# Two stores for the edge bias instead of one, and layer results kept by DMA

## What was changed

The high part of the bias is stored on a semaphore of its own (`s_csh`), as soon as it is made, and mid and low on `s_cst`. GpSimd waits for the first ahead of the next high part, and for the second ahead of the next mid part. The copies of x1 and x2 into `x_all` are made by DMAs of SyncE, not by ScalarE, and those who waited for the copies wait for the DMAs. The steps of SyncE are in a new order.

```diff
--- before.py
+++ after.py
@@ -220,7 +220,8 @@
         s_ce = sem("edge_bias_copied")
         s_cs = sem("edge_bias_split_step")
         s_c16 = sem("edge_bias_split")
-        s_cst = sem("edge_bias_kept")
+        s_csh = sem("edge_bias_high_kept")
+        s_cst = sem("edge_bias_rest_kept")
         s_abk = sem("a_and_b_kept")
         s_pturn = sem("gpsimd_turn")
         s_sturn = sem("sync_turn")
@@ -312,22 +313,41 @@
                 sp.dma_start(nb_kept[bass.ds(q * G, G), :, :].rearrange("g k n -> k g n"), nbs[:, :, :])\
                     .then_inc(s_abk, 16)
 
-            def keep_c(q):
+            def keep_c_part(q, k, done):
+                sp.dma_start(c_kept[k, bass.ds(q * G, G), :, :].rearrange("g j l -> j g l"), c16[:, k, :, :])\
+                    .then_inc(done, 16)
+
+            def keep_c_high(q):
+                sp.wait_ge(s_cs, 3 * q + 1)
+                keep_c_part(q, 0, s_csh)
+
+            def keep_c_rest(q):
                 sp.wait_ge(s_c16, q + 1)
-                for k in range(SPLITS):
-                    sp.dma_start(c_kept[k, bass.ds(q * G, G), :, :].rearrange("g j l -> j g l"), c16[:, k, :, :])\
-                        .then_inc(s_cst, 16)
+                for k in range(1, SPLITS):
+                    keep_c_part(q, k, s_cst)
+
+            def keep_x1(q):
+                sp.wait_ge(s_x1, q + 1)
+                sp.dma_start(cols(x_all, q), y0[:, :, :]).then_inc(s_x1k, 16)
+
+            def keep_x2(q):
+                sp.wait_ge(s_x2, q + 1)
+                sp.dma_start(cols(x_all, q), y1[:, :, :]).then_inc(s_x2k, 16)
 
             def step(t, on):
-                if on[1]: kept(t + 1)
-                if on[7]: keep_c(t - 7)
+                if on[7]: keep_c_rest(t - 7)
+                if on[0]: kept(t + 1)
                 if on[3]: for_l2(t - 3)
-                if on[1]: for_xq(t + 1)
+                if on[6]: keep_c_high(t - 6)
+                if on[0]: for_xq(t + 1)
+                if on[1]: keep_x1(t - 1)
                 if on[5]: keep_ab(t - 5)
-                if on[1]: for_adjq(t + 1)
+                if on[0]: for_adjq(t + 1)
+                if on[3]: keep_x2(t - 3)
 
             def within(t):
-                return {1: t + 1 < GROUPS, 3: 0 <= t - 3 < GROUPS, 5: t >= 5, 7: t >= 7}
+                return {0: t + 1 < GROUPS, 1: 0 <= t - 1 < GROUPS, 3: 0 <= t - 3 < GROUPS, 5: t >= 5, 6: t >= 6,
+                        7: t >= 7}
 
             for_xq(0)
             for_adjq(0)
@@ -362,19 +382,24 @@
             sp.wait_ge(s_abk, 32 * (GROUPS - 2))
             for b in range(2):
                 load_ab(b, b)
-            sp.wait_ge(s_cst, 16 * SPLITS * (GROUPS - 4))
+            sp.wait_ge(s_cst, 16 * (SPLITS - 1) * (GROUPS - 4))
+            sp.wait_ge(s_csh, 16 * (GROUPS - 3))
             for c in range(CR):
                 load_c(0, c, True)
             keep_ab(GROUPS - 2)
-            keep_c(GROUPS - 4)
-            keep_c(GROUPS - 3)
-            keep_c(GROUPS - 2)
+            keep_c_rest(GROUPS - 4)
+            keep_c_high(GROUPS - 3)
+            keep_c_rest(GROUPS - 3)
+            keep_c_high(GROUPS - 2)
+            keep_c_rest(GROUPS - 2)
             keep_ab(GROUPS - 1)
-            keep_c(GROUPS - 1)
+            keep_c_high(GROUPS - 1)
+            keep_c_rest(GROUPS - 1)
             for c in range(CR, CHUNKS):
                 load_c(0, c, True)
             sp.wait_ge(s_abk, 32 * GROUPS)
-            sp.wait_ge(s_cst, 16 * SPLITS * GROUPS)
+            sp.wait_ge(s_cst, 16 * (SPLITS - 1) * GROUPS)
+            sp.wait_ge(s_csh, 16 * GROUPS)
             for c in range(CHUNKS):
                 load_c(1, c, False)
             with sp.Fori(1, GRAPHS // 2) as h:
@@ -589,10 +614,6 @@
                                                 scale=lnrs[k][:, 0, g:g + 1])
                 last.then_inc(done, 1)
 
-            def keep(y, q, ready, done):
-                act.wait_ge(ready, q + 1)
-                nc.scalar.activation(cols(x_all, q), y[:, :, :], ACT.Copy).then_inc(done, 1)
-
             def l0_xT(q):
                 act.wait_ge(s_xt, q + 1)
                 act.wait_ge(s_xp, q)
@@ -634,7 +655,7 @@
             def l1_relu(q):
                 act.wait_ge(s_mh, q + 1)
                 act.wait_ge(s_x2t, q)
-                act.wait_ge(s_x2k, q)
+                free(act, s_x2k, 16 * q)
                 nc.scalar.activation(y1[:, :, :], graphs_of(3), ACT.Relu, scale=1.0 - SLOPE).then_inc(s_rl, 1)
 
             def l1_x2T(q):
@@ -692,8 +713,6 @@
                 if on[2]: l1_h(t - 2)
                 if on[0]: l0_proj(t)
                 if on[3]: normalise(1, y1, t - 3, s_x2)
-                if on[3]: keep(y1, t - 3, s_x2, s_x2k)
-                if on[1]: keep(y0, t - 1, s_x1, s_x1k)
                 if on[3]: l1_x2T(t - 3)
                 if on[1]: l0_x1T(t - 1)
                 if on[5]: l3_bias(t - 5)
@@ -791,11 +810,11 @@
 
             def l1_residual(q):
                 pool.wait_ge(s_rl, q + 1)
-                pool.wait_ge(s_x1k, q + 1)
+                pool.wait_ge(s_x1k, 16 * q + 16)
                 nc.gpsimd.tensor_tensor(y1[:, :, :], y1[:, :, :], cols(x_all, q), ALU.add).then_inc(s_xr, 1)
 
             def l2_bias(q):
-                pool.wait_ge(s_x2k, q + 1)
+                pool.wait_ge(s_x2k, 16 * q + 16)
                 pool.wait_ge(s_d2, q)
                 nc.gpsimd.tensor_tensor(x2b[:, :, :], cols(x_all, q),
                                         b2B[:, :].unsqueeze(1).to_broadcast([P, G, P]), ALU.add).then_inc(s_xb, 1)
@@ -804,7 +823,7 @@
 
             def bias_high(q):
                 pool.wait_ge(s_ce, q + 1)
-                free(pool, s_cst, 16 * SPLITS * q)
+                free(pool, s_csh, 16 * q)
                 pool.sem_inc(s_pturn)
                 nc.gpsimd.tensor_copy(c16[:, 0, :, :], crest[:, 0, :, :]).then_inc(s_cs, 1)
                 pool.wait_ge(s_cs, 3 * q + 1)
@@ -813,6 +832,7 @@
 
             def bias_rest(q):
                 pool.wait_ge(s_cs, 3 * q + 2)
+                free(pool, s_cst, 16 * (SPLITS - 1) * q)
                 pool.sem_inc(s_pturn)
                 nc.gpsimd.tensor_copy(c16[:, 1, :, :], crest[:, 1, :, :]).then_inc(s_cs, 1)
                 pool.wait_ge(s_cs, 3 * q + 3)
@@ -968,7 +988,7 @@
             def l0_sum(q):
                 dve.wait_ge(s_ag, q + 1)
                 dve.wait_ge(s_x1t, q)
-                dve.wait_ge(s_x1k, q)
+                free(dve, s_x1k, 16 * q)
                 nc.vector.tensor_tensor(y0[:, :, :], graphs_of(2), per_graph(rdeg), ALU.mult).then_inc(s_d0, 1)
                 dve.wait_ge(s_d0, 3 * q + 1)
                 nc.vector.tensor_tensor(y0[:, :, :], graphs_of(1), y0[:, :, :], ALU.add).then_inc(s_d0, 1)
```

## The program it belongs to

```python
x1 = ln(x  + relu(concat(x, (adj.T @ x) / degree) @ W0.T + b0))
h = x1 @ W1
x2 = ln(x1 + leaky(softmax(leaky(s_i + s_j)) @ h + adj @ h))
x3 = ln(x2 + d_inv_sqrt * (adj + I) @ (d_inv_sqrt * (x2 @ W2)) + b2)
# the fourth layer, for every pair (i, j) of nodes
h = relu(x3 @ eW1[:H] [i] + x3 @ eW1[H:] [j] + e_b1)
y = layernorm(h @ eW2 + e_b2) * gamma + beta
out = ln(x3 + sum_j adj[i, j] * y[i, j])
```

## Where the time went without the edit

| | us |
|---|---|
| median of 3 runs | 3032.64 |
| lowest, highest | 3024.51, 3070.53 |
| profiled execution, its own time | 3027.22 |
| its span | 3025.4 |
| ScalarE busy | 2786.7 (92%) |
| GpSimd busy | 2734.8 (90%) |
| TensorE matmul busy | 2629.1 (87%) |
| VectorE busy | 2573.6 (85%) |

### One profiled run, no edit

One profiled execution on the slowest core, in us unless ns is written; L12 is line 12 of the kernel. 1 busy time (PEld: TensorE's weight loads), 2 busy tenths in 40 slices (PEclk: granted clock), 3 DMA queues, 4 the chain that ended last, 5 costly groups with the idle time before them and its releaser, 6 DMA issues.

```text
span 3025.4 us, 98521 instructions
## 1 busy us (share of the span) xinstructions
PE 2629.1 (87%) x19792; PEld 2452.4 (81%) x20130; DVE 2573.6 (85%) x10517; ACT 2786.7 (92%) x18627; POOL 2734.8 (90%) x7515
## 2 busy tenths in 40 slices
PE   5888699888888888889888888888898888888897
PEld 4766488888888888888888888888888888888887
DVE  4877399888888888889888888888898888888898
ACT  3888599999999999999999999999999999999998
POOL 2556599999999999999999999999999999999998
PEclk9999799999999999999999999999999999999999
DMA  3343200000000000000000000000000000000000
GB/s 96 112 125 95 62 6 8 8 8 7 8 9 9 8 9 6 8 9 8 9 8 6 9 8 8 9 6 8 9 8 9 8 6 9 8 8 8 6 8 7
DMA packets 117454, 58.04 MB, mean 19 GB/s; under 512 B 32064, under 2 KB 115520, under 8 KB 117056
## 3 DMA queue, kind: packets, MB, share of 16 engines
q1 hardware_dynamic: 117056, 54.69, 6.6%
HBM read 35.78 MB, written 18.87 MB: 18 GB/s over the span
## 4 chain that ended last, share of the span: by engine, by line
ACT 50%; POOL 29%; issue 10%; PE 7%; DVE 2%; DMA 1%; SPq 0%; POOLq 0%; ACTq 0%; DVEq 0%
ACT junk L717 38%; POOL hid L842 28%; ACT hida L708 6%; PE psum L559 4%; ACT sd L725 2%; ACT y L588 2%; PE psum L400 1%; ACT att L625 1%; DVE acc L1099 1%; PE psum L552 1%; DMA c_kept<-c 0%; PE psum L487 0%; POOL fin L848 0%; PE psum L520 0%; PE psum L433 0%
## 5 line engine op out<-in xcount | busy, mean ns | idle before, releaser
L842 POOL TENSOR_SCALAR hid<-ab 128x128 f32<-128x128 f32 x7168 | 2500.2, 368 | 79.8 <-PE psum L559 77.8
L717 ACT ACTIVATE junk<-psum 128x128 f32<-128x128 f32 x8192 | 2396.8, 615 | 68.5 <-PE psum L559 62.2
L717 ACT ACTIVATION_READ_ACCUMULATOR junk<-psum 128x1 f32 x8192 | 2328.8, 548 | 0.0
L1099 DVE SCALAR_TENSOR_TENSOR acc<-psum,wt,acc 128x128 f32<-128x128 f32 x8064 | 2159.1, 335 | 0.0
L559 PE MATMUL psum<-w2c,hid 128*128 128x128 f32 x14336 | 1960.9, 278 | 215.4 <-DVE acc L1099 162.8
L559 PEld LDWEIGHTS psum<-w2c,hid 128*128 128x128 f32 x14336 | 1963.4, 195 | 66.4
L552 PE MATMUL psum<-cb,ones 128*128 128x512 bf16 x1727 | 667.5, 386 | 82.1 <-DVE acc L1099 59.9
L708 ACT ACTIVATE hida<-ab 128x128 f32<-128x128 f32 x1024 | 525.8, 737 | 0.0
L552 PEld LDWEIGHTS psum<-cb,ones 128*128 128x128 bf16 x2048 | 200.8, 98 | 353.9 <-DVE acc L1099 334.2
L1071 DVE RECIPROCAL rs<-sd 128x16 f32<-128x16 f32 x512 | 129.7, 253 | 320.1 <-ACT sd L725 317.0
L725 ACT ACTIVATE sd<-ss,eps_c 128x16 f32<-128x16 f32 x512 | 311.5, 608 | 43.0 <-issue 43.0
(11 more groups left out here) (124 smaller groups left out, 1217.5 us busy)
## 6 DMA issues: line engine op xcount, KB each, us to landing
cb<-c_kept SPq DMA_DIRECT2D x512, 10.5 KB
c_kept<-c SPq DMA_DIRECT2D x48, 128.0 KB, 3.1
xq<-in_x_dram SPq DMA_DIRECT2D x16, 256.0 KB, 2.8
adjq<-in_adj_dram SPq DMA_DIRECT2D x16, 256.0 KB, 2.9
x_all<-in_x_dram SPq DMA_DIRECT2D x16, 256.0 KB, 3.4
adj_all<-in_adj_dram SPq DMA_DIRECT2D x16, 256.0 KB, 3.8
adjr<-in_adj_dram SPq DMA_DIRECT2D x16, 256.0 KB, 2.8
a_kept<-ats SPq DMA_DIRECT2D x16, 256.0 KB, 2.4
```

Of the source, the lines that this page charges most:

```text
L717: last = nc.scalar.activation(junk[:, slot * J + m, :], z_of(c, m), ACT.Square, accum_out=ss[:, slot, m:m + 1])
L842: last = nc.gpsimd.tensor_scalar(hid[:, h % HR, m, :], ab[:, buf, 0, :], BIG, ab[:, buf, 1, j:j + 1], ALU.min, ALU.max)
L1099: nc.vector.scalar_tensor_tensor(out=a, in0=z_of(c, m), scalar=wt[:, slot, m:m + 1], in1=before, op0=ALU.mult, op1=ALU.add).then_inc(s_acc, 1)
```

## On the chip

Slower: a run takes 6.9% more time than it did.

The kernel became slower: 3239.80 us (3237.39 to 3244.43, 4 runs) against 3036.01 us (3024.51 to 3070.53, 4 runs), a ratio of 1.0687 with a 95% interval of 1.0650 to 1.0723. The profiled execution took 3244.43 us, with a span of 3242.6 us and a mean granted clock of 0.950 (0.975 before).

The account below looks back on a forecast made before the run. Most of the 3025 us was taken to be the untouched fourth layer. Gains of 1 + 2.5 + 4 = 7.5 us took 3032.6 to 3025.1 us, put a little lower at 3023 us, range 3011 to 3035 us.

Parts of the forecast that it names:

- the fourth layer is left alone: Most of the 3025 us is the fourth layer; the change acts only on the pipeline and its drain, up to 360 us.
- the removal of ScalarE's copies: Full pipeline steps: 1.15 us of copies go, the 0.52 us TensorE wait grows to about 1.6; only filling steps gain, about 1 us.
- The steps of the pipeline: Storing the bias's high part earlier saves about 0.2 us a step, 2 to 3 us over some ten steps.
- The drain: High split passes early; rest split and first hidden rows come 4.0 us sooner, at 347.1 instead of 351.12 us.
- The way to slower that I named: ScalarE's relu waits for x2's DMA store before overwriting y1: 26 us over 13 steps, about 3051 us; slower by over 2%: 0.01.

Follow-up runs that it names:

- the bias part alone: Kernel after with ScalarE copying x1 and x2 again, keeping the bias stores on two semaphores and SyncE's new order: 3017.55 us, ratio 0.9977 to the kernel before.
- both loops where they stood before: Kernel after with one instruction less in VectorE's setup and 15 single-column copies on ScalarE ahead of its fourth layer: 3008.04 us, ratio 0.9949.

## Afterwards

### Why the prediction was wrong

The forecast was 3023 us, a little faster; measured were 3239.80 us. The main cause is the place of VectorE's loop over the graphs of the fourth layer in VectorE's program. The wait on the x1 copy now counts in sixteens, which costs VectorE one register operation inside the pipeline's loop. That moves the fourth layer's loop from instruction 670 to 671, and from there each of the 61 jumps back to its top waits some 3.6 us, with two packets of the instruction queue in every wait: 218.6 us of idle time at the first instruction of a graph, where before there was none. Taking one unused instruction out of VectorE's setup, with the whole change in place, gave 2937.85 us, 302 us less; putting one trivial copy into the kernel before gave 3302.74 us, 278 us more; and putting 40 trivial instructions into the changed kernel ahead of the loop, which then starts at 711, gave 2936.04 us, with no gaps.

**That the fourth layer is left alone.** This is the step that failed. The prediction took it that a stage whose text is not edited keeps its time, and summed only over the first 360 us. The loss of 204 us lies wholly behind them. The page before had a hint that I read past: ScalarE's square root waited 43.0 us for "issue", for nothing that the profile shows. Those are 29 waits, one in every second graph, each with two packets of the instruction queue beside it, as at VectorE's gaps.

**The gap costs more than itself.** One instruction cost 278 to 302 us, and VectorE's idle time at the gaps was 221.7 and 218.6 us in those kernels. Around the gap looked at closely TensorE was busy for 2.14 of 4.5 us, and its granted clock was 0.50, 1.2 GHz, over the next 4.5 us. Its busy time over the run was 2690.1 us with the gaps and 2599.0 without, 91 us for the same matmuls. With the gaps gone the mean granted clock rose from 0.950 to 0.993, so the lower clock came from them. How the rest of the loss, 56 to 83 us, divides between the slower clock and other effects of a gap was not measured.

**The change also brought a gain that I did not see.** I counted nothing for the removal of ScalarE's copies but about 1 us in the filling steps, since in a full step a wait for TensorE takes their place. For the pipeline that was right: the wait ahead of x1T went from 0.52 to 0.94 us and a new one of 0.75 us came ahead of x2T, 1.69 us in all against the 1.6 forecast. The 1 us of the filling steps no run measured alone. But the copies and their register operation, 15 instructions, stood ahead of ScalarE's loop too, and without them its 43.0 us of waits at the square root are gone. With 15 tiny copies put back ahead of that loop, once, the kernel with VectorE's loop set right took 3008.04 instead of 2937.85 us; the kernel before with 15 ScalarE instructions less took 2940.01 us against 3023.84, of which 6 to 9 us are the work left out. So about 70 to 80 us were won by place, and hidden behind the larger loss. From the 2938 us with VectorE's loop set right, the 278 us that the gaps cost the kernel before would lead to 3216 us and not to 3240. So the effects of the two places do not simply add, or the two sets of runs differ; the kernel before took 3036.01 us in one and 3024.99 us in the other.

**The steps of the pipeline: right.** Forecast were 0.2 us a step from the earlier store of the high part. GpSimd has one degree instruction a step; from the eighth to the fifteenth it took 126.43 us before (130.99 to 257.42) and 124.53 after (128.68 to 253.21), 0.27 us a step. With the bias part alone, and ScalarE's copies in place, it took 124.60 us (128.92 to 253.52), so the copies are indeed worth next to nothing here.

**The drain: right.** Forecast were 4.0 us there and 7.5 us in all, and GpSimd's mid part to be split at 347.1 us instead of 351.12. It was split at 343.98, and the first hidden rows began 7.1 us sooner. The high split passed early, at 328.66 instead of 348.12 us, as forecast. SyncE issued the stores that the mid split waits for at 339.14 instead of 342.72 us, 3.6 us sooner for all that came ahead, and the mid split followed 4.84 us behind that instead of 8.40, which is another 3.6 us against the 4.0 forecast. With the bias part alone the kernel took 3017.55 us, 7.4 us less than before (ratio 0.9977, 0.9966 to 0.9989). Whether the DMAs in place of the copies add anything of their own is not settled: with both loops where they stood before, the ratio was 0.9949 (0.9926 to 0.9971), which overlaps that.

**The way to slower that I named did not happen.** I feared that ScalarE's relu would wait for the x2 store before it could overwrite y1, up to 26 us. In none of the ten steps between 100 and 280 us of the profile after did the relu wait.

### What to carry to other kernels

The program of an engine has a layout, and a long loop, here of 292 and of 376 instructions, can be fast at one start in it and slow at another. An edit that adds or drops a single instruction ahead of such a loop, a register operation for a wait's count included, can move the time by more than the edit is worth: compare the counts of instructions ahead of each long loop, look for idle time put down to "issue" at the same instruction in every pass and for the packets of the instruction queue, and try a few places before an edit is judged. Here the same change is 6.9% slower or 2.9% faster by one instruction on one engine. A stage whose text is not edited is not thereby one whose time is kept.

### What the runs showed of the hardware that was not expected

- A loop of 292 instructions on VectorE ran without gaps from starts 670 and 711 and with a gap of about 3.6 us at each jump back from 671. Two packets of the instruction queue start in each of the 61 gaps; with them the queue moved 5.68 MB instead of 3.17 MB.
- ScalarE's loop of 376 instructions waits 1.5 us a pass at its square root, 43.0 us in all, from start 673 and not at all from 658, though the instruction queue has as many packets with either (387 in the kernel before, 388 in the changed one). These waits were worth 70 to 80 us, more than their own length. TensorE's granted clock was 0.50 for 4 us behind the one looked at, and its busy time over the run was 2629.1 us with them and 2588.7 without; how much of the rest the clock makes was not measured.
- The gaps can be told from a single mean of the page: TensorE's matmuls on the hidden rows took 275 ns each with no gaps, 278 ns with ScalarE's, 284 ns with VectorE's and 286 ns with both.
